# Routing of a token group one image behind its attention in place of two, in a two-layer attention and expert kernel

## What was changed

Transposes, logits and bias additions go from lag 5 to lag 4, choice, counts, places and index from lag 6 to lag 5. The loop has one step less. The normalised tiles are written in three parts, the first two at the end of the step at lag 3, the third at the start of the next. For this the moments of a group's norm come right behind its last statistics (k = 2) and not at the end of the step. On GpSimd all nine scatters of group 1 stand in one piece ahead of the last group's `rstd6(3)`; before, three stood ahead of it and six behind. The bank of the third logit transposes of group 2, and what it waits for, follow from the new order.

```diff
--- before.py
+++ after.py
@@ -915,8 +915,7 @@
         PT = pt_tiles
         PT_AT = [0, P - SS % P]
         hT, lT = wide1, wide2
-        SPLIT = 3
-        LAST = B + 5
+        LAST = B + 4
         gidx = sb("gidx", [P, NT], I32)
         prob = sb("prob", [P, NT])
         local = ExitStack()
@@ -998,7 +997,7 @@
 
         def l_bank(g, c):
 
-            return bank[0] if c == 2 and 2 * g + 5 > B else bank[4 + c % 2]
+            return bank[0] if c == 2 and 2 * g + 4 >= B else bank[4 + c % 2]
 
         def router_in(g, c):
 
@@ -1048,9 +1047,8 @@
                 rstd6(1)
                 scatter(0, range(GT))
                 rstd6(2)
-                scatter(1, range(0, SPLIT))
+                scatter(1, range(GT))
                 rstd6(3)
-                scatter(1, range(SPLIT, GT))
                 scatter(2, range(GT))
                 pool.wait_ge(pv, NB_SS * B)
                 for j in range(NYE):
@@ -1257,28 +1255,28 @@
                                 dve.wait_ge(xn5, stats + 3)
                             for t in range(3 * k, 3 * k + 3):
                                 ins = nc.vector.bn_stats(st[stats % 2][:, t, :], R[:, GT * stats + t, :])
-                        if k == 2 and behind(n, 5) is not None:
-                            add_bias(behind(n, 5), 0)
-                            add_bias(behind(n, 5), 1)
+                            if k == 2:
+                                norm_moments(d, ins, GT, stats % 2, P, EPS_C if n in (0, 1) else EPS_T,
+                                             var5 if n in (0, 1) else var6, mean=0.5 if n in (0, 1) else -0.5)
+                        if k == 2 and behind(n, 4) is not None:
+                            add_bias(behind(n, 4), 0)
+                            add_bias(behind(n, 4), 1)
                         if k == 3 and 0 <= n - 1 < B:
                             attended(n - 1, (0, 1, 2))
-                        if k < 3 and behind(n, 6) is not None:
-                            (route_max, route_first, route_slot)[k](behind(n, 6))
-                        if k == 4 and behind(n, 6) is not None:
-                            place_counts(behind(n, 6))
-                    if stats is not None:
-                        norm_moments(d, ins, GT, stats % 2, P, EPS_C if n in (0, 1) else EPS_T,
-                                     var5 if n in (0, 1) else var6, mean=0.5 if n in (0, 1) else -0.5)
+                        if k < 3 and behind(n, 5) is not None:
+                            (route_max, route_first, route_slot)[k](behind(n, 5))
+                        if k == 4 and behind(n, 5) is not None:
+                            place_counts(behind(n, 5))
                     if n == -2:
                         low_halves(n)
                         apply5(1)
                     if 0 <= n + 1 < B:
                         low_row(n + 1)
-                    if behind(n, 6) is not None:
-                        place_sums(behind(n, 6))
-                        place_index(behind(n, 6))
                     if behind(n, 5) is not None:
-                        add_bias(behind(n, 5), 2)
+                        place_sums(behind(n, 5))
+                        place_index(behind(n, 5))
+                    if behind(n, 4) is not None:
+                        add_bias(behind(n, 4), 2)
                     if n > -2:
                         low_halves(n)
                     if 0 <= n - 1 < B:
@@ -1342,8 +1340,21 @@
                         act.wait_ge(l_ps, 3 * g if g == ROUTED else 3 * g + c - 1)
                     nc.scalar.activation(router_in(g, c)[:], l_bank(g, c)[:, :CH], ACT.Copy).then_inc(l_xt, 1)
 
+                def apply6(g, c):
+                    if c == 0:
+                        act.wait_ge(rs6, 2 * g + 2)
+                        if g == NG - 1:
+                            act.wait_ge(pv, NB_SS * (B - 1))
+                        elif g >= 2:
+                            act.wait_ge(sc6[g % 2], 16 * GT * (g // 2))
+                        else:
+                            act.wait_ge(t_ps, 3 * (g + 3))
+                    for t in range(3 * c, 3 * c + 3):
+                        ins = nc.scalar.activation(xn_buffer(g)[:, t, :], R[:, GT * g + t, :], ACT.Identity,
+                                                   bias=nmr[g % 2][:, t:t + 1], scale=rstd[g % 2][:, t:t + 1])
+                    ins.then_inc(xn6, 1)
+
                 for n in range(-3, LAST):
-                    g = behind(n, 4)
                     for k in range(NB_SS):
                         if 0 <= n < B:
                             m = JB[k][1]
@@ -1359,26 +1370,15 @@
                                 act.wait_ge(st_ok, n + 1)
                             nc.scalar.activation(sH[n % 2][:].rearrange("r (h n) -> r h n", h=2), halves(psum[2]),
                                                  ACT.Copy, scale=konst[:, K_SGN:K_SGN + 1]).then_inc(sh_ok, 1)
+                        if k == 0 and behind(n, 4) is not None:
+                            apply6(behind(n, 4), 2)
+                        if k == 1 and behind(n, 4) is not None:
+                            router_copy(behind(n, 4), 0)
+                            router_copy(behind(n, 4), 1)
                         if k == 1 and behind(n, 5) is not None:
-                            router_copy(behind(n, 5), 0)
-                            router_copy(behind(n, 5), 1)
-                        if k == 1 and behind(n, 6) is not None:
-                            p = behind(n, 6) % 2
-                            act.wait_ge(d6, behind(n, 6) + 1)
+                            p = behind(n, 5) % 2
+                            act.wait_ge(d6, behind(n, 5) + 1)
                             nc.scalar.activation(lx[p][:], lx[p][:], ACT.Exp).then_inc(ex6, 1)
-                        if g is not None and k < 3:
-                            if k == 0:
-                                act.wait_ge(rs6, 2 * g + 2)
-                                if g == NG - 1:
-                                    act.wait_ge(pv, NB_SS * (B - 1))
-                                elif g >= 2:
-                                    act.wait_ge(sc6[g % 2], 16 * GT * (g // 2))
-                                else:
-                                    act.wait_ge(t_ps, 3 * (g + 3))
-                            for t in range(3 * k, 3 * k + 3):
-                                ins = nc.scalar.activation(xn_buffer(g)[:, t, :], R[:, GT * g + t, :], ACT.Identity,
-                                                           bias=nmr[g % 2][:, t:t + 1], scale=rstd[g % 2][:, t:t + 1])
-                            ins.then_inc(xn6, 1)
                         if k == 3 and 0 <= n < B:
                             act.wait_ge(v_ps, n + 1)
                             if n >= 2:
@@ -1389,12 +1389,16 @@
                                 ins = nc.scalar.activation(V[n % 2][:m, kk, :C], psum[2][:m, at:at + C], ACT.Copy,
                                                            scale=gam[:m])
                             ins.then_inc(v_ok, 1)
+                        if k == 4 and behind(n, 3) is not None:
+                            apply6(behind(n, 3), 0)
                     if 0 <= n + 1 < B:
                         act.wait_ge(mT, n + 2)
                         nc.scalar.activation(K[(n + 1) % 3][64:65, :SS], psum[1][0:1, :SS], ACT.Copy).then_inc(mH, 1)
-                    if behind(n, 5) is not None:
-                        router_copy(behind(n, 5), 2)
+                    if behind(n, 4) is not None:
+                        router_copy(behind(n, 4), 2)
                     high_halves(n)
+                    if behind(n, 3) is not None:
+                        apply6(behind(n, 3), 1)
 
                 def store(e):
                     act.wait_ge(ye7, e + 1)
@@ -1518,7 +1522,7 @@
                         banks_empty()
                     elif c == 2 and l_bank(g, c) is not bank[0]:
                         banks_empty()
-                    elif c == 2 and 2 * g + 5 > B + 2:
+                    elif c == 2 and 2 * g + 2 >= B:
                         pe.wait_ge(lg_ok, 3 * g)
                     for t in range(3):
                         last = nc.tensor.transpose(l_bank(g, c)[:, t * P:(t + 1) * P],
@@ -1553,7 +1557,7 @@
 
                 transposes(-3)
                 for n in range(-2, LAST):
-                    g = behind(n, 5)
+                    g = behind(n, 4)
                     for k in range(NB_SS):
                         if 0 <= n - 1 < B and k < NB_SS - 1:
                             attend(n - 1, k)
@@ -1573,8 +1577,8 @@
                             project_v(n)
                         if k == (4 if n < B else 1) and g is not None:
                             router_transposes(g, 2)
-                        if k == 4 and behind(n, 6) is not None:
-                            counts(behind(n, 6))
+                        if k == 4 and behind(n, 5) is not None:
```

(1 more changed line is left out.)

## The program it belongs to

```python
x = x + _L1_conv_ref(_ln_c(x), Wq, Wk, Wv, gamma)      # attention per image, 576 tokens each
t = _to_tokens(x)
t = t + _L1_ffn_ref(_ln_t(t), switch_w, switch_b, expert_w, expert_b)

def _L1_ffn_ref(x, switch_w, switch_b, expert_w, expert_b):
    xf = x.reshape(N, D)                                # N = 4608
    logits = xf @ switch_w.T + switch_b
    probs = softmax(logits)
    route_probs = max(probs); routes = argmax(probs)
    oh = one_hot(routes, E)                             # E = 16
    pos = cumsum(oh, axis=0)[n, routes[n]] - 1          # place of the token in its expert
    keep = pos < int(1.2 * N / E)                       # capacity 345
    buf = zeros((E, capacity, D)).at[routes, pos].set(xf)
    y = einsum('ecd,efd->ecf', buf, expert_w) + expert_b[:, None, :]
    out = where(keep, y[routes, pos], xf) * route_probs
```

## Where the time went without the edit

| | us |
|---|---|
| median of 3 runs | 482.55 (481.33 to 483.22) |
| the profiled execution | 481.54 |
| its span in the trace | 479.5 |
| PE busy | 376.6 (79%) |
| DVE busy | 315.8 (66%) |
| ACT busy | 162.3 (34%) |
| POOL busy | 122.2 (25%) |

### Its profile

How to read it: one execution, slowest core, us unless ns; L and a number is a source line. 1 busy time by engine, 2 the same in 40 slices (tenths; PEclk the granted TensorE clock), 3 DMA queues, 4 the chain that set the end, 5 groups by cost and what they waited for, 6 DMA issues and landing times.

```text
span 479.5 us, 6876 instructions
## 1 busy us (share of the span) xinstructions
PE 376.6 (79%) x2123; PEld 318.0 (66%) x2123; DVE 315.8 (66%) x1009; ACT 162.3 (34%) x345; POOL 122.2 (25%) x139
## 2 busy tenths in 40 slices
PE   0875394986999999998657999998888608886961
PEld 0875393974887887887446999997887508832420
DVE  6874786777565565569466677765659522579876
ACT  2452124445233323332215455763744402400000
POOL 2333026002800000002000760101065850067700
PEclk9999755556999999999756899999999556999977
DMA  6970000000900000000021111110010118613213
GB/s 165 277 252 23 17 8 1 1 0 14 410 39 1 0 0 0 0 0 1 2 49 25 32 32 32 26 34 6 2 38 25 44 62 276 234 39 99 56 54 98
DMA packets 22905, 29.64 MB, mean 62 GB/s; under 512 B 4120, under 2 KB 18265, under 8 KB 22622
## 3 DMA queue, kind: packets, MB, share of 16 engines
q1 hardware_dynamic: 18846, 22.62, 15.6%
q0 software_dynamic: 1728, 3.54, 2.5%
q10 hardware_dynamic: 2304, 3.15, 1.8%
HBM read 13.48 MB, written 12.78 MB: 55 GB/s over the span
## 4 chain that ended last, share of the span: by engine, by line
PE 25%; DVE 14%; POOL 3%; ACT 3%; issue 3%; DMA 2%; SPq 0%; DVEq 0%; ACTq 0%
DVE R L1308 7%; PE ps L1510 6%; POOL slots L1033 3%; PE ps L1591 3%; PE ps L1623 3%; PE ps L1478 2%; PE ps L1490 2%; DVE R L1297 1%; PE ps L1497 1%; PE ps L1603 1%; DVE mx L1110 1%; PE ps L1460 1%; PE ps L1459 1%; PE ps L1458 1%; PE ps L1532 1%
## 5 line engine op out<-in xcount | busy, mean ns | idle before, releaser
L155 POOL TENSOR_TENSOR rstd<-sm,neg_half 128x9 f32<-128x9 f32 (+1 forms) x20 | 32.5, 1623 | 222.7 <-DVE sm L149 222.6
L749 PE MATMUL ps<-wide,gu_w 128*128 (+1 forms) x108 | 51.9, 481 | 2.2 <-PEq L646 2.2
L821 ACT ACTIVATE s<-ps 128x384 f32<-128x384 f32 (+1 forms) x60 | 29.5, 491 | 67.4 <-PE ps L753 67.0
L1510 PE MATMUL ps<-V,wide 128*128 128x129 f32 x400 | 51.5, 276 | 0.0
L780 PE MATMUL ps<-h,wd 128*128 128x384 f32 x120 | 49.8, 497 | 1.6 <-DVE h L865 1.1
L1510 PEld LDWEIGHTS ps<-V,wide 128*128 128x128 f32 x400 | 48.4, 192 | 0.0
L860 DVE TENSOR_TENSOR t<-ps,s 128x384 f32<-128x384 f32 x48 | 26.7, 557 | 30.3 <-ACT s L821 30.0
L1308 DVE SCALAR_TENSOR_TENSOR R<-ps,dense_w,R 128x128 f32<-128x128 f32 x144 | 37.7, 343 | 8.4 <-PE ps L1623 8.4
L1110 DVE TENSOR_REDUCE mx<-ps 128x1 f32<-128x576 f32 (+1 forms) x40 | 29.9, 751 | 11.9 <-PE ps L1478 11.7
L753 PE MATMUL ps<-wide,gu_w 128*128 (+1 forms) x108 | 37.0, 343 | 0.3 <-DVE t L860 0.3
L750 PE MATMUL ps<-wide,gu_w 128*128 (+1 forms) x108 | 37.0, 342 | 0.0
(11 more groups left out here) (196 smaller groups left out, 845.1 us busy)
## 6 DMA issues: line engine op xcount, KB each, us to landing
slots<-zrow SPq DMA_DIRECT2D x7, 768.0 KB, 8.9
xe<-slots SPq DMA_DIRECT2D x16, 192.0 KB, 3.9
slots<-wide ACTq DMA_DIRECT2D x16, 192.0 KB, 2.0
xall<-in_x SPq DMA_DIRECT2D x8, 288.0 KB, 3.7
out<-R SPq DMA_DIRECT2D x12, 192.0 KB, 2.4
Q<-sQK SPq DMA_DIRECT2D x8, 144.0 KB, 2.4
K<-sQK SPq DMA_DIRECT2D x8, 144.0 KB, 2.5
ew<-in_ew SPq DMA_DIRECT2D x1, 1024.0 KB
```

Source lines behind the costliest of these rows:

```text
L155: nc.gpsimd.tensor_tensor(rstd[p][:rows, :n], sm[p][:rows, 5, :n], neg_half[:rows, :n], ALU.pow).then_inc(rstd_ok, 1)
L749: nc.tensor.matmul(o, gu_w[0][:, w], xTH[:, at], start=True, stop=False)
L821: nc.scalar.activation(s4[q][:r], bank[q][:r, :CH], ACT.Silu).then_inc(s_ok[q], 1)
L1510: last = nc.tensor.matmul(bank[6 + k // 3][:, k % 3 * (C + 1):(k % 3 + 1) * (C + 1)], PT[n % 2][:, jk, i0:i0 + P], V[n % 2][:, jk, :], sta ...
```

## A guess before measuring

The hand-over from attention to the experts was taken as the bound, with TensorE idle 11.19 us. Terms 4.4 + 0.5 + 1 - 1.7 = 4.2 us faster gave 478.3 us, range 475.8 to 480.8.

## Timing with the edit

Slower: a run takes 1.2% more time than it did.

The changed kernel takes 489.39 us against 483.26 us before (medians of 20 runs each), a ratio of 1.0124 with an interval of 1.0092 to 1.0155: slower by 1.2%, about 6 us. The ratio is taken over the fast executions of both kernels and so is not quite that of the medians. The forecast was 478.3 us. The profiled execution took 485.56 us, with a span of 483.6 us against 479.5; a second profile of the same kernel has a span of 486.3 us.

The account below looks back on a forecast made before the run.

Parts of the forecast that it names:

- the queue of fifteen scatters: GpSimd before the experts: group 2's index stops waiting for group 1's scatters; index to last issue 14.7 to 10.3 us.
- 0.5 us less from the last attention addition to group 2's index: VectorE after attention: same work in both kernels, 8.6 us, less 0.5 us of bias additions.
- the end of attention comes 1.7 us later: Last attention steps: group 2's transposes and logits, and routing between maxima in odd images, cost 1 to 2 us.
- the routing of group 1 that leaves the last image: VectorE's stretch in the last image: group 1's routing leaves it, worth about 1 us.
- partly in gaps: TensorE, last attention matmuls: group 2's transposes and logits, about 3 us together, would stand partly in idle gaps.
- counter-case: Groups 0 and 1's routing exposed in images 5 and 7, TensorE-held even images returning nothing: about 483.5 us.
- routing among the maxima: VectorE in odd images: routing shares them with statistics, between maxima TensorE waits for; part of the 1 to 2 us.
- The strongest way to the other side: Routing of groups 0 and 1, some 5.5 us of VectorE each, fully exposed in images 5 and 7: about 483.5 us.

Follow-up runs that it names:

- the two kernels timed last: Changed kernel with group 0 alone put back: 490.76 us, ratio 1.0198; changed kernel with the old order on GpSimd alone: 498.53 us, ratio 1.0365.

## Review

### Why the prediction was wrong

The main cause of the measured outcome: the attention steps grew from 76.5 to 88.9 us, 12.4 us, and the shorter scatter queue gave back only about 4. The forecast had the end of attention move by less than 1 us; it came at 379.98 us in place of 368.20. (A step goes from one copy of the K row by ScalarE to the next; step n attends image n-1; meant are steps 3 to 8.) In numbers at the last scatter: +12.4 from the steps, -0.6 for a start that was that much earlier in the profile, -1.1 between the last addition and the index, -4.2 from the index to the last scatter, 6.5 us together, as in the rows (391.51 to 397.99). The timed loss is 1.24% of 483.3 us, 6.0 us.

Of the 12.4 us, about 9.1 are the order of the work at full clock, and 3.3 are falls of TensorE's clock. The 9.1 come from putting together the full-clock times of the changed order: 13.1, 16.3, 17.5, 16.7 and 22.0 us for steps 3, 4, 5, 6 and 7 with 8, 85.6, against 76.5. The second and third are from the kernel that had the changed attention order with the old order of scatters, where steps 4 and 5 ran at a clock of 1.00. That kernel bears the sum out by itself: its steps 3 to 8 took 87.2 us with one short fall of the clock, 10.7 more than before, and such a fall costs about 1.6.

By the kernels that moved parts alone, the 9.1 us are, as an estimate, 2 for group 0's tiles, transposes and logits, 3 for group 0's choice of expert, and 4 for groups 1 and 2, nearly all of it in step 6, where group 1's logits went.

Point by point:

- That the queue of fifteen scatters falls away and is worth 4.4 us: right. From the index to the last scatter it took 10.5 us in place of 14.7. Putting the old GpSimd order back into the changed kernel moved the last scatter from 398.0 to 405.0 us, and the kernel to 1.0365 of the time before. Group 1's index came at 371.7 us and not at 360 to 362, and its scatters ended at 383 and not at 373; that was still ahead of group 2's index at 387.5.
- That VectorE needs about 0.5 us less from the last attention addition to group 2's index: right in kind, 7.5 us in place of 8.65, 1.1 us.
- That the end of attention comes 1.7 us later through router work and choice, less 1 us for the routing of group 1 that leaves the last image: this is the step that failed. The term priced group 2's matmuls in the last steps, "partly in gaps", and there it was not too low: steps 7 and 8, which exchanged group 1's logits for group 2's, took 22.04 us in place of 21.88. What it left at nothing, without a reason, were the transposes and logits of groups 0 and 1, which go into steps 4 and 6, though its own counter-case had the even steps held by TensorE. The window of step 4 before shows no gaps: TensorE busy 12.10 of 12.29 us. With group 0's transposes and logits in it the step took 16.3 us at full clock, 4.0 more, half work and half waits; group 1's made step 6 3.7 us longer (12.94 to 16.67). With group 0's early move alone, all other groups as before and no scatter queue saved, the kernel took 489.3 us, ratio 1.0153, as much as with the whole change; there about 5.2 of the 10.1 us by which steps 3 to 8 grew are the order and 4.9 the clock, taking 1.6 us for a short fall and 3.3 for a long one.
- That routing among the maxima costs VectorE something in odd steps was named and put too low. Two kernels that differ only in where group 0's choice stands show it: step 5 took 19.08 us with the choice in it and 16.11 without, 3.0 us, and over steps 5 to 8 the early place cost 3.2 us more than the old one. The 3.0 are 0.9 us more work on TensorE, 1.0 more of waits for maxima and 1.1 of a wait ahead of the counts. Odd steps have nine tiles of statistics and the moments on VectorE beside the choice, and the old place had it in even steps; that this makes the difference is likely, but no run took the statistics away.
- What left a step was given back only in part. With group 0's logits moved and its choice in its old place, steps 4 to 6 took 46.9 us in place of 42.4, and two falls of the clock are some 3.3 of these 4.5. So of the 4.0 that step 4 lost, steps 5 and 6 returned nearly 3. Group 1's 3.7 us in step 6 brought nothing back at the end, since group 2's logits took their place in steps 7 and 8.
- The strongest way to the other side was told as group 0's and 1's choice exposed in steps 5 and 7, with 483.5 us. The direction came true, the place only in step 5, and two things were missing in it: TensorE's router work in steps 4 and 6, of which step 4 was full, and the clock.

The engines' order turns a wait for one thing into a wait for all behind it. The Trainium skill says this in "PSUM — Partial Sum Buffer", section "Engine vs sequencer instructions": the queues of ScalarE, VectorE and GpSimd are strictly first in, first out, and TensorE's matmuls start and complete in program order. The traces agree: with group 0 put back to its old place, TensorE stood 2.29 us before group 2's transposes, for tiles that waited for an rstd behind nine scatters on GpSimd (its input was ready 6.0 us before it started), while an attention block stood right behind them in its order and ran at once when they were through.

The clock: in the profile of before it is 1.00 from 279 to 370 us. In both profiles of the changed kernel it is at half, 1.2 in place of 2.4 GHz, from 318.5 to 321.9 us and from 325.3 to 328.7 us, ten attention matmuls taking 2.36 us in place of 1.28:

```profile
318.78 2.36 PE L1514 MATMUL ps<-V,wide 128*128 128x129 f32 x10
329.01 1.28 PE L1514 MATMUL ps<-V,wide 128*128 128x129 f32 x10
```

All seven profiles of a changed order (the changed kernel twice, five variants) have one to three such falls ahead of the end of attention, each about 1.6 us dear where it is short: 16.3 against 18.0 us for step 4, 17.5 against 19.1 for step 5, 16.65 against 18.2 for step 6. They begin near short waits of TensorE, most of 1.1 to 1.5 us, but a wait of 1.45 us in step 7 was followed by a fall in the two kernels that moved only work of group 0 (366.5 and 364.4 us) and by none before (357.7 us), so what starts one is not settled. The Trainium skill's page "TensorE: Matmul & The Clock Gate", section "A second HAM failure mode: psum-queue depth-cycling", describes a kernel whose brief, frequent idling between groups of matmuls makes the clock swing between its two levels. By that rule the new waits bring the falls; the falls in all seven profiles and none in the one of before agree with it, and the like waits of 1.45 us with unlike outcomes leave it open.

What stays open: no kernel was run in which the order was changed and the clock stayed full throughout, so the 3.3 us of the clock in the changed kernel are a difference of steps between kernels, and not a run; the nearest is the one with a single fall. The profiled span grew by 4.1 us in one profile of the changed kernel and by 6.8 in the other, with the last scatter at the same time in both (397.99 and 397.89); the first got the full clock back earlier in the experts (last bias addition there at 421.81 against 423.60 us). In the changed kernel and in the two kernels timed last the median was 3 to 4 us above the profiled execution, and before 1.7 us, which no trace here explains.

### What to carry to other kernels

Before work is moved one step forward, read the busy share of each engine in the very step that it goes to, and what the engine's next waiter is there; a mean over the loop hides steps that are 98% full beside steps with room. Look at the period of what is already there as well: a job can cost more in a step whose engine has another one than in the next, here 3.2 us. And give work that runs behind a step's mark to the step that it came from, or a step will seem to cost nothing, or to give nothing back. And where a later group shares buffers or a queue with an earlier one, the move of the one forces that of the other, so the price is to be summed over all of them against a gain that comes once, at the end.

### What the runs showed of the hardware

- TensorE's clock fell to half in attention steps in which it was busy 88% and 81% of the time (15.81 of 17.98 us, 15.49 of 19.09), at the same place in two profiles of one kernel (318.5 and 325.3 us). A short fall of 3 to 4 us cost about 1.6 us, as half of TensorE's time in it would; a long one, from 367.1 to 374.0 us in the kernel with group 0 alone moved, goes with steps 7 and 8 at 25.15 us in place of 21.9, 3.3 us more.
- Scatters on GpSimd kept their pace of 1.26 us each in all kernels, wherever they stood, with 1.36 to 1.54 us behind the first of a run. So a queue of them has a price that can be added up: 15 of them 18.1 us from first to last issue (386.90 to 405.01), 9 of them 10.2 us (387.79 to 397.99).
